# Accumulating scatters, later block sums and reordered first loads in an attention and mixture-of-experts kernel

## The chip, the cores and the metric

The kernel runs on one core of a Trainium2 chip. The metric is the device time of one launch in microseconds. Engines are PE (TensorE), DVE (VectorE), ACT (ScalarE), POOL (GpSimd) and SP (SyncE, which here only issues DMAs).

## The reference

The input x holds 2 sequences of 2048 tokens with 512 features, in fp32. What is computed:

```
xn  = layernorm(x)                                  # no gain or bias
Q, K, V = xn@Wq+bq, xn@Wk+bk, xn@Wv+bv              # 16 query heads, 2 key/value heads, 32 wide
attn = causal_softmax(Q K^T / sqrt(32)) V           # 8 query heads per key/value head
a   = attn @ Wo + bo
s   = softmax(xn @ gate_w)                          # 8 experts; the two largest s are kept, not renormalised
routed = sum over the two experts e of s_e * (silu(xn@w_gate[e]) * (xn@w_up[e])) @ w_down[e]   # 352 wide
shared = (silu(xn@sw_gate) * (xn@sw_up)) @ sw_down                                             # 704 wide
out = x + a + routed + shared
```

## The kernel before, in words

Every fp32 operand of a large product is split into a high part (fp32r, written by ACT) and a low part (what is left, written by DVE or POOL); a product is three matmuls, high x high, high x low, low x high. Tokens lie in 32 tiles of 128 rows, 8 batches of four tiles. The kernel is four blocks of code, each with one instruction stream per engine; the streams are joined by semaphores alone, and an engine runs its stream in order. There is no scheduler at run time.

**A, projections and shared expert.** Weights come through `raw`, a ring of three pieces (L212 to L241 on SP). ACT writes the high parts in the order: input weights `hi_in`, first x tiles `upper_x`, shared gate/up weights `hi_gu`, shared down weights `hi_dn`; then it goes through the batches. DVE writes the low parts of the input weights and of two gate/up pieces, POOL those of the other two gate/up pieces (L313) and of the down weights (L318). For each batch PE makes four groups of query columns, keys, values and the gate (L691), then the shared expert's gate and up (six chunks `c`), and the down product (L775) for four tiles, whose first tile waits until the low parts of all chunks of h are there (`h_lo`, written by POOL at L341). DVE does layernorm statistics for the next batch beside chunks 0 to 3 and normalises at chunk 3. The shared expert's result with residual and bias goes to `y_scratch`, normalised rows to `xn_scratch`, queries and keys to scratch tensors in column form. Near the end each token's two experts are chosen, and its slot in a list sorted by expert is computed; an expert's slots are padded to whole tiles of 128.

**B, attention.** There are 8 units (a sequence and a group of four query heads) of four query blocks of 512 queries: 32 blocks `b`. A block is a run of steps `g`, one key tile of 128 each; the last four steps are on the diagonal and masked, steps before them are full. For each step PE makes scores for four heads (L1274), ACT takes the exponential (L1137) into one of eight buffers, and PE adds the product with the values (`weigh`, L1289). The exponent's maximum is subtracted inside the score product, as two extra rows of the queries: for that, `pieces` of a block two ahead compute all scores once more (PE L1252), DVE takes their maxima (L1171 to L1181), `fin` closes them (L1195 to L1206) and SP writes them into the rows with 8 small DMAs (`set_max`, L1047). For the denominator POOL adds up the exponentials of full steps (`prob_sum`, L1093); after the block's last step PE sums with a matrix of ones over the four diagonal steps (L1302) and over `prob_sum` (L1307), DVE inverts (L1213 to L1219), and POOL multiplies the block's output (L1101). `layout(g)` writes the order of PE's work in a step: pieces, three of the next step's scores, `weigh`, the block's `sums` if it ends here, the fourth score; `spread_over_steps` deals the pieces over the steps by `main_time`, an estimate of a step's length. Between additions POOL scatters each token's number to its slots (L1113, indirect DMA).

**C, routed experts.** The slots are 72 tiles; I call the work on one a visit. POOL copies the slot's tokens into an index (L1420) and gathers the rows of `xn_scratch` into one of two buffers `xg` (L1422), two visits ahead; it waits only for the transposes that read the buffer last. PE, in visit t: transposes of h of t-1 (L1561), gate/up product of t (L1569), transposes of x of t+1 (L1551), y product of t-1 (L1582). The expert is read from a table, and its weights, all loaded once, are split again in each visit by ACT and DVE. ACT splits the down weights (L1466, after the y product that read the last ones) and then copies y to `ye` (L1493). SP stores `ye` to `slot_out_scratch` (L1409), in its stream behind the loads of all experts' weights.

**D, output.** For each token tile POOL gathers the rows of its two experts (L1653, L1657), PE multiplies attention by Wo (L1673), DVE adds `y_scratch` (L1697) and the two rows times their weights (L1701, L1707), and ACT stores the tile (L1725).

Of the kernel before, what the change touches and what calls it, by code (L numbers as in the profile page):

```python
# [7 lines left out]
AX = mybir.AxisListType  # L8
# [4 lines left out]
P = 128  # L13
# [4 lines left out]
def layer_kernel(nc, x, Wq, bq, Wk, bk, Wv, bv, Wo, bo, gate_w, w_gate, w_up, w_down,  # L18
# [13 lines left out]
    SLOT_TILES = 2 * B * T // P + E  # L32
# [16 lines left out]
    xn_d = dram("xn_scratch", (TILES * P, D))  # L49
    qT_d = dram("q_columns_scratch", (2, D, B * T))  # L50
    kT_d = dram("k_columns_scratch", (2, KV, B * T))
    y_d = dram("y_scratch", (TILES, P, D))
    slot_d = dram("slot_token_scratch", (SLOT_TILES * P, 1), I32)
    ys_d = dram("slot_out_scratch", (SLOT_TILES * P, D))
    at_d = dram("attention_scratch", (B * GROUPS, P, T))
    ys_t = ys_d.rearrange("(t p) d -> t p d", p=P)
# [19 lines left out]
    with outer:  # L76
# [7 lines left out]
        slot_of = keep("slot_of", [P, 2, TILES], I32)  # L84
        token = keep("token", [P, TILES], I32)
        row_i = keep("row_i", [P, 2, 2, TILES], I32)
        weight_of = keep("weight_of", [P, 2, TILES])
        expert_of = keep("expert_of", [P, SLOT_TILES], I32)
        slot_token = keep("slot_token", [P, SLOT_TILES], I32)


        with ExitStack() as ctx:
# [14 lines left out]
            raw = sb("raw", [P, 3, GU])  # L107
# [28 lines left out]
            def table(piece, at):  # L136

                return raw[:, piece, at:at + TILES * E].rearrange("p (t e) -> p t e", e=E)

            TE = TILES * E  # L140
            score, tmp, both = table(0, 0), table(0, TE), table(0, 2 * TE)
            chosen = raw[:, 0, 3 * TE:5 * TE].rearrange("p (c t e) -> p c t e", c=2, e=E)
            left = table(1, 0)
# [5 lines left out]
            zero_slots = sb("zero_slots", [P, SLOT_TILES], I32)  # L149
# [3 lines left out]
            owner = xs[:, 0:2, :].rearrange("p a n -> p (a n)")[:, 0:E * SLOT_TILES].rearrange(  # L153
                "p (e s) -> p e s", e=E)
# [12 lines left out]
            gu_lo_pool = sem("gu_lo_pool")  # L167
# [39 lines left out]
            def _(sp):  # L207
# [5 lines left out]
                def load_raw(piece, parts):  # L213

                    if piece < 2 * DK + 1:
                        wait(sp, raw_read, piece - 2)
                    else:
                        sp.wait_ge(gu_lo_pool, piece - 2 * DK)
# [15 lines left out]
                for c in range(0, SC, 2):  # L234
                    parts = [((0, D), sw_down[c * P:(c + 1) * P, :])]
                    if c + 1 < FULL:
                        parts += [((D, 2 * D), sw_down[(c + 1) * P:(c + 2) * P, :])]
                    else:
                        parts += [((D, 2 * D, 0), sw_down[FULL * P:HS, :]),
                                  ((D, 2 * D, S_REST), sw_down[FULL * P:HS, :])]  # L240
                    load_raw(2 * DK + c // 2, parts)  # L241
# [10 lines left out]
                def store_y(t):  # L252
                    sp.wait_ge(y_done, t + 1)
                    sp.dma_start(y_d[t], y_sb[:, t % 2]).then_inc(y_stored[t % 2], 16)
# [3 lines left out]
                for i in range(BATCHES):  # L258
# [12 lines left out]
                    sp.dma_start(kT_d[1, :, cols], kT_l[KV:2 * KV, :].bitcast(F32)).then_inc(k_stored, 16)  # L271
                    load_xr(TB * i)
# [5 lines left out]
                    for t in range(TB * i, TB * (i + 1)):  # L278
                        store_y(t)
                        if t + 2 < TB * (i + 1):  # L280
                            load_xr(t + 2)
                sp.wait_ge(xn_stored, 16 * BATCHES)
# [7 lines left out]
            def _(pool):  # L290
                for g in range(GROUPS):
# [9 lines left out]
                                   base=0, channel_multiplier=1).then_inc(consts, 1)  # L301
                pool.memset(all_ones[:], 0.0).then_inc(made, 1)
# [8 lines left out]
                for c in range(2, DK):  # L311
                    pool.wait_ge(gu_hi, c + 1)
                    pool.tensor_tensor(gu_l[:, c, :], raw[:, (DK + c) % 3, :], gu_h[:, c, :], ALU.subtract  # L313
                                       ).then_inc(gu_lo_pool, 1)
# [11 lines left out]
                pool.iota(token[:], [[P, TILES]], base=0, channel_multiplier=1).then_inc(made, 1)  # L326
                pool.memset(all_ones[:], 1.0).then_inc(made, 1)
                pool.memset(zeros[:], 0.0).then_inc(made, 1)
                pool.memset(zero_slots[:], 0).then_inc(made, 1)
                pool.wait_ge(made, 8)  # L330
                pool.affine_select(out=earlier[:], in_=all_ones[:], pattern=[[1, P]], compare_op=ALU.is_gt, fill=0.0,
                                   base=0, channel_multiplier=-1).then_inc(made, 1)
                pool.dma_start(slot_d.rearrange("(p t) o -> p (t o)", p=P), zero_slots[:]).then_inc(cleared, 16)
# [16 lines left out]
            def _(act):  # L350
# [30 lines left out]
                for c in range(0, SC, 2):  # L381
                    hi_dn(c)
# [21 lines left out]
                for i in range(BATCHES):  # L404
                    base = OUTS * i
                    for g in range(GROUPS):
                        act.wait_ge(out_done, base + g + 1)
                        m = GROUPS * i + g
                        if m >= 2:
# [12 lines left out]
                                   ).then_inc(kv_act, 1)  # L422
                    for c in range(SC):
# [11 lines left out]
            def _(dve):  # L435
# [55 lines left out]
                for c in range(2):  # L491
                    lower_in(c)
                lower_x(0, 0)
                lower_in(2)
                lower_x(0, 1)
                lower_in(3)
                lower_x(0, 2)
                lower_x(0, 3)
                for c in range(2):
# [3 lines left out]
                    dve.wait_ge(gu_lo, c + 1)  # L503
                    dve.sem_inc(raw_read, 1)
# [83 lines left out]
                for i in range(BATCHES):  # L588
# [17 lines left out]
                    for c in range(SC):  # L606
# [4 lines left out]
                        if c == 0:  # L611
                            wait(dve, h_last, i)
# [1148 lines left out]
```

## Time and profile before

| | us |
|---|---|
| three runs | 2497.02, 2503.48, 2507.7 (median 2503.48) |
| the profiled execution's own time | 2506.19 |
| its span, first to last instruction | 2503.8 |
| PE busy | 2221.7 (89% of the span) |
| DVE busy | 1566.9 (63%) |
| ACT busy | 1246.2 (50%) |
| POOL busy | 1178.7 (47%) |
| mean granted clock of PE | 0.941 |

The stages run one after another: A from 0 to about 580 us, B to about 1838, C to about 2372, D to the end. A share of busy time over the whole span mixes these stages, so the rows below are mostly taken from one of them.

### The profile page before, as it was taken

To read this page: it belongs to the slowest core of one execution; us is meant where nothing else is said; L and a number is where in the kernel's file an instruction comes from. 1 tells how busy PE (TensorE), PEld (TensorE's weight loads), DVE (VectorE), ACT (ScalarE), POOL (GpSimd) and SP (SyncE) were. 2 spreads that over 40 slices of the span, in tenths; PEclk is the share of its full clock that TensorE was granted. 3 is DMA by queue.
4 is the path that set the end of the run, shared out by engine and by line. 5 is a ranking of instruction groups with operands and counts; after the bars stand their busy time and mean duration, and the time that the engine had idled before them with its cause. 6 is when DMAs were issued, how large, how long until landed. Compare 5 with 4: busy or idle time off the path is not lost. (4 is left out here: it accounts for less than half of the span.)

```text
span 2503.8 us, 38737 instructions
## 1 busy us (share of the span) xinstructions
PE 2221.7 (89%) x12420; PEld 1559.1 (62%) x12420; DVE 1566.9 (63%) x2826; ACT 1246.2 (50%) x2349; POOL 1178.7 (47%) x608
## 2 busy tenths in 40 slices
PE   5999999993988998989899898989746999999887
PEld 4777777772554555545455454545335999999765
DVE  3333333343776675767677676756046999999777
ACT  3221222220345554645566464556536999999721
POOL 3111111110258596778959596786741222222166
PEclk9999999996689999999999999989977999999999
DMA  6322232226001102101210200000064222222299
GB/s 194 106 93 89 88 101 93 80 72 151 13 18 35 35 19 48 35 18 35 48 35 19 52 18 22 6 9 10 10 220 140 79 78 75 78 79 78 79 349 319
DMA packets 122761, 195.52 MB, mean 78 GB/s; under 512 B 23856, under 2 KB 48432, under 8 KB 122256
## 3 DMA queue, kind: packets, MB, share of 16 engines
q1 hardware_dynamic: 104768, 149.49, 20.0%
q0 software_dynamic: 13264, 36.04, 4.6%
q10 hardware_dynamic: 4608, 8.39, 0.9%
q8 instruction: 75, 1.23, 0.2%
q14 instruction: 46, 0.38, 0.1%
HBM read 121.95 MB, written 71.37 MB: 77 GB/s over the span
## 5 line engine op out<-in xcount | busy, mean ns | idle before, releaser
L1093 POOL TENSOR_TENSOR prob_sum<-prob_sum,probs 128x2048 f32<-128x2048 f32 x168 | 768.6, 4575 | 346.1 <-ACT probs L1137 331.1
L1137 ACT ACTIVATE probs<-p_sc 128x512 f32<-128x512 f32 (+3 forms) x1184 | 564.5, 529 | 453.9 <-PE p_sc L1277 290.8
L1274 PE MATMUL p_sc<-q_stack,keys 98*128 98x512 f32 (+3 forms) x1280 | 476.5, 407 | 33.1 <-DMA q_stack<-max_T 30.3
L1252 PE MATMUL p_prep<-keys,q_stack 96*128 96x512 f32 (+3 forms) x1280 | 401.7, 398 | 59.1 <-DVE chunk_max L1171 24.3
L1274 PEld LDWEIGHTS p_sc<-q_stack,keys 98*128 98x128 f32 x1280 | 235.8, 194 | 320.5 <-ACT probs L1137 226.4
L1171 DVE TENSOR_REDUCE chunk_max<-p_prep 128x1 f32<-128x1024 f32 x256 | 304.0, 1217 | 91.6 <-PE p_prep L1252 91.4
L1174 DVE CUSTOM_DVE_ANT_0 masked_scores<-p_prep,masked_tail 128x640 f32<-128x640 f32 (+3 forms) x256 | 253.5, 1020 | 124.4 <-PE p_prep L1252 124.2
L1252 PEld LDWEIGHTS p_prep<-keys,q_stack 96*128 96x128 f32 x1280 | 231.1, 201 | 126.7 <-DVE chunk_max L1171 42.2
L1289 PE MATMUL p_o<-probs,v_all 128*32 128x512 f32 (+3 forms) x2368 | 282.3, 550 | 0.4 <-ACT probs L1137 0.4
L1509 DVE TENSOR_TENSOR gu_lr<-w_gu,gu_hr 128x704 fp32r<-128x704 f32 x288 | 243.2, 886 | 15.0 <-issue 11.0
L1458 ACT ACTIVATE gu_hr<-w_gu 128x704 fp32r x288 | 210.7, 783 | 3.4 <-PE p_ur L1569 2.4
L341 POOL TENSOR_TENSOR hT_l<-hf,hT_h 128x512 fp32r<-128x512 f32 x40 | 51.5, 1288 | 334.6 <-ACT hT_h L402 334.6
L1420 POOL COPY index<-slot_token 128x1 int32 (+1 forms) x72 | 38.1, 529 | 338.9 <-PE p_xr L1551 196.1
L1181 DVE CUSTOM_DVE_ANT_0 masked_scores<-p_prep,masked_tail 128x128 f32<-128x128 f32 (+3 forms) x256 | 112.9, 486 | 63.2 <-PE p_prep L1252 63.1
L691 PE MATMUL p_out<-xT_h,gu_h 128*128 128x512 f32 x352 | 140.4, 399 | 0.0
L691 PE MATMUL p_out<-xT_h,gu_l 128*128 128x512 f32 x352 | 139.5, 396 | 0.0
L691 PE MATMUL p_out<-xT_l,gu_h 128*128 128x512 f32 x352 | 139.5, 396 | 0.0
L1518 DVE TENSOR_TENSOR dn_lr<-w_dn,dn_hr 128x512 fp32r<-128x512 f32 (+1 forms) x216 | 135.7, 684 | 2.6 <-ACT dn_hr L1466 2.4
L1213 DVE STREAM_TRANSPOSE sum_T<-p_prep 128x512 f32<-128x512 f32 x32 | 22.9, 717 | 173.1 <-PE p_prep L1307 164.3
L1466 ACT ACTIVATE dn_hr<-w_dn 128x512 fp32r (+1 forms) x216 | 120.5, 622 | 20.3 <-PE p_yr L1582 20.3
L617 DVE TENSOR_TENSOR hf<-p_out,act_g 128x512 f32<-128x512 f32 (+1 forms) x48 | 33.1, 691 | 147.0 <-PE p_out L691 137.4
L1277 PE MATMUL p_sc<-masked_below_diagonal,ident_r 128*128 128x128 f32 x512 | 122.8, 246 | 0.0
(201 smaller groups left out, 4153.7 us busy)
## 6 DMA issues: line engine op xcount, KB each, us to landing
q_stack<-q_columns_scratch SPq DMA_DIRECT2D x96, 256.0 KB, 4.8
slot_out_scratch<-ye SPq DMA_DIRECT2D x72, 256.0 KB, 2.0
xs<-in_L_attn_x SPq DMA_DIRECT2D x8, 1024.0 KB, 7.8
xn_scratch<-xn SPq DMA_DIRECT2D x8, 1024.0 KB, 5.2
q_columns_scratch<-qT_h SPq DMA_DIRECT2D x32, 256.0 KB, 2.0
q_columns_scratch<-qT_l SPq DMA_DIRECT2D x32, 256.0 KB, 2.0
xr<-in_L_attn_x SPq DMA_DIRECT2D x32, 256.0 KB, 2.9
y_scratch<-y_sb SPq DMA_DIRECT2D x32, 256.0 KB, 2.0
```

What stands on the lines that cost most here:

```text
L691: ins = pe.matmul(dst, w_(c), x_[:, c, :], start=(c == 0 and j == 0), stop=(c == DK - 1 and j == 2))
L1093: pool.tensor_tensor(prob_sum[:, b % 2], prob_sum[:, b % 2], probs_of(g), ALU.add).then_inc(added, 1)
L1137: act.activation(probs_of(g)[:, h_, q0:QB], p_sc[:, n % SC_BANKS, q0:QB], ACT.Exp, scale=SCALE).then_inc(exp_done, 1)
L1171: dve.tensor_reduce(chunk_max[:, b % 2, at:at + 1], bank, AX.X, ALU.max).then_inc(x_read, 1)
L1174: dve.tensor_tensor_reduce(out=masked_scores[:, n % 2, 0:cols], in0=bank[:, 0:cols], in1=mask[:, 2 * QB - cols:2 * QB], scale=1.0, scalar= ...
L1252: return pe.matmul(bank[:, at:at + cols], q_stack[0:KROWS, u % 2, qb, h_, t * P:(t + 1) * P], k_[:, k0:k0 + cols], start=True, stop=True)
L1274: ins = pe.matmul(bank[:, q0:QB], keys[:, u // 2 % 2, kt * P:(kt + 1) * P], q_stack[:, u % 2, qb, h_, q0:QB], start=True, stop=full(g))
L1277: ins = pe.matmul(bank[:, q0:q0 + P], ident_r[:], above_r[:], start=False, stop=True)
L1289: ins = pe.matmul(p_o[h_ * DH:(h_ + 1) * DH, q0:QB], v_, probs_of(g)[:, h_, q0:QB], start=(kt == 0), stop=end_of_block(g))
L1458: act.activation(gu_h[:, c], w_gu[:, bass.ds(e, 1), c].rearrange("p a b n -> p (a b) n"), ACT.Copy).then_inc(gu_hi, 1)
L1509: dve.tensor_tensor(gu_l[:, c], w_gu[:, bass.ds(e, 1), c].rearrange("p a b n -> p (a b) n"), gu_h[:, c], ALU.subtract).then_inc(gu_lo, 1)
L1518: dve.tensor_tensor(dn_l[0:r, c, :], w_dn[0:r, bass.ds(e, 1), c, :].rearrange("p a n -> p (a n)"), dn_h[0:r, c, :], ALU.subtract).then_inc ...
```

## The change

A. The loads, high parts and low parts of the first weights are interleaved with those of the first x tiles and, for gate/up, with batch 0's query groups; all gate/up low parts are on DVE; the down weights are loaded after batch 0's k stores and split ahead of batch 0's first silu. Statistics are taken two tiles per chunk, normalising comes at chunk 2. The down product of a batch's first tile waits chunk by chunk. Routing tables lie in `xs`, not in `raw`; in `raw`'s space lie the keys of the first pair and the queries of the first block, which SP loads at the end of the batch before the last. A slot's record is now a pair of token and weight, and `xn_scratch` and `y_scratch` have 128 rows more, of zeros, to which empty slots point.

B. SP loads queries 1 and 2, then sets the maxima of block 0, then loads the rest. The last full step of a block is summed by PE with the diagonal steps, not added by POOL. The sums of a block stand after `weigh` of the next block's first step. `fin` is four reductions. `weigh_out` and `take_out` come a step or a head later.

C. 71 slot tiles. `ye` has two buffers and is scaled by the slot's weight. SP's store goes; POOL adds `ye` into `y_scratch` by an accumulating indirect DMA (`give`). POOL's stream is unrolled.

D. The gathers and weighted adds go; DVE adds the Wo product and `y_scratch` in one operation. Wo is loaded and split in four pieces, and the stream is unrolled.

The core of the diff:

```diff
-    SLOT_TILES = 2 * B * T // P + E
+    SLOT_TILES = 2 * B * T // P + E - 1
...
-                for c in range(DK):
-                    hi_in(c)
-                for t in range(TB):
-                    upper_x(0, t)
-                for c in range(DK):
-                    hi_gu(c)
-                for c in range(0, SC, 2):
-                    hi_dn(c)
+                hi_in(0)
+                hi_in(1)
+                upper_x(0, 0)
+                upper_x(0, 1)
+                hi_in(2)
+                upper_x(0, 2)
+                hi_in(3)
+                upper_x(0, 3)
...
                     for g in range(GROUPS):
+                        if i == 0:
+                            hi_gu(g)
...
+                    for c in range(0, SC, 2):
+                        if i == 0:
+                            hi_dn(c)
                     for c in range(SC):
                         silu(i, c)
...
-                        if t == 0:
-                            pe.wait_ge(h_lo, FULL * (i + 1))
                         for c in range(FULL):
+                            if t == 0:
+                                pe.wait_ge(h_lo, FULL * i + c + 1)
...
+                out_ = gap[0] + next_[0:1] + gap[1] + next_[1:2] + gap[2] + next_[2:3] + [("weigh", g)]
+                if g > 1 and end_of_block(g - 1):
+                    out_.append(("sums", block_of(g - 1)))
+                if g + 1 == NG:
+                    out_.append(("sums", block_of(g)))
+                out_ += next_[3:4]
...
-                load_k(0)
-                for b in range(2 * NQB):
+                load_q(1)
+                load_q(2)
+                set_max(0)
+                for b in range(3, 2 * NQB):
                     load_q(b)
                 load_k(1)
-                set_max(0)
...
-                    dve.tensor_scalar(hi, rows, -1.0, None, ALU.mult).then_inc(fin_step, 1)
+                    dve.tensor_reduce(hi, pair[:, :, 0:1], AX.X, ALU.max).then_inc(fin_step, 1)
...
-                    for j, g in enumerate(range(last - 4, last)):
+                    for g in range(last - 5 if more else last - 4, last):
...
-                with sp.Fori(0, SLOT_TILES) as t:
-                    sp.wait_ge(y_out, t + 1)
-                    sp.dma_start(tile(ys_t, t), ye[:]).then_inc(y_stored, 16)
...
+                def gather(t):
+
+                    wait(pool, xT_done, t - 1)
+                    pool.indirect_dma_start(xg[:, t % 2], None, xn_d, bass.IndirectOffsetOnAxis(slot[:, t, 0:1], 0)
+                                            ).then_inc(gathered[t % 2], 16)
+
+                def give(t):
+
+                    pool.wait_ge(y_out, t + 1)
+                    wait(pool, y_stored, 16 * t)
+                    pool.indirect_dma_start(y_d, bass.IndirectOffsetOnAxis(slot[:, t, 0:1], 0), ye[:, t % 2], None,
+                                            compute_op=ALU.add).then_inc(y_stored, 16)
+
+                gather(0)
+                gather(1)
+                for t in range(SLOT_TILES):
+                    if t + 2 < SLOT_TILES:
+                        gather(t + 2)
+                    give(t)
...
-                        act.activation(ye[:], p_y[:], ACT.Copy).then_inc(y_out, 1)
+                        act.activation(ye[:, 1 - k], p_y[:], ACT.Copy, scale=slot_weight[:, bass.ds(t - 1, 1)]
+                                       ).then_inc(y_out, 1)
...
+                    dve.tensor_tensor(acc[:, k, :], p_a[:, t % 2], y_in[:, k], ALU.add).then_inc(out_done, 1)
```

## Rows read from the trace of the kernel before

**Rows 1.** Busy time by stretch: A, B, C, D; columns in the first line.

```profile
core 0: us, PE busy (x) PEld busy (x) DVE busy (x) ACT busy (x) POOL busy (x), PEclk, DMA share, GB/s
0.00:580.00 580.00, 536.55 (x2308) 424.32 (x2308) 212.91 (x471) 134.40 (x210) 112.06 (x100) 0.98 0.31 101
624.00:1812.00 1188.00, 1082.67 (x6824) 599.66 (x6823) 774.57 (x1465) 634.43 (x1312) 854.46 (x259) 0.94 0.11 25
1852.00:2371.00 519.00, 490.69 (x2871) 454.52 (x2870) 472.45 (x716) 450.64 (x788) 107.77 (x138) 0.97 0.30 97
2371.00:2504.00 133.00, 99.91 (x384) 73.19 (x384) 90.48 (x129) 22.02 (x33) 82.36 (x96) 0.92 0.96 325
```

**Rows 2.** Waits, whole span: waiting line, releaser, us in total, times, longest.

```profile
PE p_prep L1307 <- POOL prob_sum L1093: 65.2, 14, 14.7
...
PE p_prep L1252 <- DVE chunk_max L1171: 24.3, 39, 1.9
...
PE p_dn L775 <- POOL hT_l L341: 14.3, 8, 2.0
...
PE p_out L691 <- DVE qT_l L593: 6.0, 1, 6.0
...
ACT ye L1493 <- DMA slot_out_scratch<-ye: 24.7, 1, 24.7
```

**Rows 3.** Timeline of PE, first 45 us: start, duration, line, [idle before].

```profile
25.19 0.80 PE L691 MATMUL p_out<-xT_h,in_h 128*128 128x512 f32 x1 [1.41 <-DVE xT_l L478]
...
44.08 0.79 PE L691 MATMUL p_out<-xT_h,in_h 128*128 128x512 f32 x1 [6.04 <-DVE qT_l L593]
```

**Rows 4.** Busy time in stretches of 2 us around one hole in A.

```profile
152.00:154.00 2.00, 0.25 (x1) 0.28 (x2) 0.69 (x1) 1.16 (x3) 1.26 (x1) 1.00 1.04 366
154.00:156.00 2.00, 2.00 (x7) 1.57 (x7) 1.62 (x3) 1.40 (x3) 0.00 (x0) 0.62 0.85 203
156.00:158.00 2.00, 2.00 (x7) 1.55 (x6) 0.36 (x1) 0.00 (x0) 0.00 (x0) 0.52 1.03 394
```

**Rows 5.** Timeline of the start of B, PE and SP's queue.

```profile
592.64 2.41 PE L1252 MATMUL p_prep<-keys,q_stack 96*128 96x128 f32 x6 [13.90 <-DMA q_stack<-q_columns_scratch]
...
603.74 5.04 SPq L1047 DMA_DIRECT2D q_stack<-max_T  x8
623.59 0.79 PE L1274 MATMUL p_sc<-q_stack,keys 98*128 98x512 f32 x1 [22.28 <-DMA q_stack<-max_T]
```

**Rows 6.** Groups of instructions by line: busy us, mean ns, idle before.

```profile
L1093 POOL TENSOR_TENSOR prob_sum<-prob_sum,probs 128x2048 f32<-128x2048 f32 x168 | 768.6, 4575 | 346.1 <-ACT probs L1137 331.1
...
L1198 DVE TENSOR_SCALAR max_aug<-row_max 128x16 fp32r<-128x16 f32 x32 | 49.4, 1545 | 1.1
```

**Rows 7.** Timeline at the end of one block of B.

```profile
1241.05 2.36 PE L1302 MATMUL p_prep<-probs,ones_v 128*32 128x512 f32 x32
...
1249.84 0.98 POOL L1113 DMA_INDIRECT slot_token_scratch<-token,row_i  x1 [0.15 <-issue]
1251.13 0.97 POOL L1113 DMA_INDIRECT slot_token_scratch<-token,row_i  x1 [0.30 <-issue]
```

**Rows 8.** Timeline of one visit of C.

```profile
2107.28 0.40 PE L1582 MATMUL p_yr<-dn_hr,hT_lr 96*128 96x512 f32 x1
...
2107.81 1.67 ACT L1466 ACTIVATE dn_hr<-w_dn 128x512 fp32r x3 [0.25 <-PE p_yr L1582]
...
2109.39 0.58 ACT L1493 ACTIVATE ye<-p_yr 128x512 f32<-128x512 f32 x1
...
2111.74 0.60 PE L1551 MATMUL p_xr<-ident,xg 128*128 128x128 f32 x4
...
2114.05 0.40 PE L1582 MATMUL p_yr<-dn_hr,hT_lr 96*128 96x512 f32 x1
```

**Rows 9.** The tile xg: its gathers' time from issue to landing.

```profile
DMA to landing us min/median/max: 3.2/3.4/10.3
```

More of the change, by code:

```diff
@@ L422, in _ @@
                                    ).then_inc(kv_act, 1)
+                    for c in range(0, SC, 2):
+                        if i == 0:
+                            hi_dn(c)
                     for c in range(SC):
@@ L809, in layer_kernel, with keys, queries @@
             SC_BANKS = 3
+            def keys(u):
+                return (k_early, k_other)[u // 2 % 2]
+            def queries(b):
+                n = b % (2 * NQB)
+                return q_rest[:, n - 1] if n else q_early
             p_sc = ctx.enter_context(nc.psum_tensor("p_sc", [P, SC_BANKS, QB], F32))
@@ L874, in layer_kernel @@
             for g in range(NG):
-                if full(g) and not head_of_block(g):
+                if full(g) and full(g + 1) and not head_of_block(g):
                     adds += 1
@@ L1273, in scores @@
                     bank = p_sc[:, n % SC_BANKS]
-                    ins = pe.matmul(bank[:, q0:QB], keys[:, u // 2 % 2, kt * P:(kt + 1) * P],
-                                    q_stack[:, u % 2, qb, h_, q0:QB], start=True, stop=full(g))
+                    ins = pe.matmul(bank[:, q0:QB], keys(u)[:, kt * P:(kt + 1) * P],
+                                    queries(block_of(g))[:, h_, q0:QB], start=True, stop=full(g))
                     if not full(g):
@@ new lines, in _ @@
+                for t in range(TILES):
+                    k = t % RING
+                    wait(sp, at_lo, t - RING + 1)
+                    sp.dma_start(at[:, k], at_d[t // KT * GROUPS:(t // KT + 1) * GROUPS, :,
+                                                t % KT * P:(t % KT + 1) * P].rearrange("g p q -> p g q")
+                                 ).then_inc(at_loaded[k], 16)
+                    wait(sp, out_done, t - RING + 1)
+                    sp.dma_start(y_in[:, k], y_t[t]).then_inc(y_loaded[k], 16)
@@ L1688, in _ @@
-                lower(0, 0)
-                def body(t, k):
-                    if not (isinstance(t, int) and t + 1 == TILES):
-                        lower(t + 1, (k + 1) % RING)
-                    s_ = k % 2
+                    dve.tensor_tensor(at_l[:, t % 2], at[:, t % RING], at_h[:, t % 2], ALU.subtract
+                                      ).then_inc(at_lo, 1)
+                for g in range(GROUPS):
+                    dve.wait_ge(wo_hi, g + 1)
+                    dve.tensor_tensor(wo_l[:, g, :], wo[:, g, :], wo_h[:, g, :], ALU.subtract).then_inc(wo_lo, 1)
+                    if g == 0:
+                        lower(0)
@@ L1727, in body, with upper @@
-                def body(t, k):
-                    upper(t, k)
-                    if beyond(t, 2):
-                        store(t - 2, k)
-                rounds(act, body)
-                for t in (TILES - 2, TILES - 1):
-                    store(t, t % RING)
+                def upper(t):
+                    act.wait_ge(at_loaded[t % RING], 16 * (t // RING + 1))
+                    wait(act, a_done, t - 1)
+                    act.activation(at_h[:, t % 2], at[:, t % RING], ACT.Copy).then_inc(at_hi, 1)
@@ new lines, in store @@
+                def store(t):
+                    act.wait_ge(out_done, t + 1)
+                    act.dma_start(ot[t], acc[:, t % RING, :]).then_inc(out_stored[t % RING], 16)
+                for g in range(GROUPS):
+                    act.wait_ge(wo_loaded, 16 * GROUPS)
+                    act.activation(wo_h[:, g, :], wo[:, g, :], ACT.Copy).then_inc(wo_hi, 1)
+                    if g == 0:
+                        upper(0)
+                for t in range(TILES):
+                    if t + 1 < TILES:
+                        upper(t + 1)
+                    if t >= 1:
+                        store(t - 1)
```

332 lines of the change are left out of this document (141 added, 191 removed).

## The prediction

> **What bounds the kernel now.** I read the busy time by stage first [rows 1]. Its four stretches are the projections and the shared expert (A), attention (B), the routed experts (C) and the output stage (D). TensorE (PE) is busy 93%, 91%, 95% and 75% of them, no other engine over 72% except in C, where DVE and ACT follow PE closely. So A to C are PE chains with holes, and in D the DMA share is 0.96: there the bound is bytes. Then the waits by line [rows 2]: the holes have names. In B it is the sums of a block (L1307), which wait 65.2 us in 14 places for POOL's running sum of probabilities; in A the down product waits 8 times for the low part of h; in C one 24.7 us stall of ye behind its own store. A hole costs more than its length: before 154 PE was idle for most of two microseconds, and in the four after it the granted clock was 0.62 and 0.52, which is the lower level, 1.2 GHz, for most of them [rows 4]. That is 0.38 x 2 + 0.48 x 2 = 1.7 us lost behind a hole of about 2 us. Last I read one visit of C on all engines [rows 8], because the change reorders POOL there.
>
> **The change part by part.** The sum is made against the profiled execution, 2506.2 us (span 2503.8 and 2.4 around it); it lies 2.7 above the median of the runs, 2503.5, and I take that off at the end.
>
> *A, 34 saved.* The weights for the shared expert's down product no longer stand on ACT ahead of batch 0's projections, so the 6.0 us hole before the product at 44.08 goes [rows 2, 3], with 2 of low clock behind it. Interleaving the first weights with the first x tiles brings the first product forward from 25.19; I take 4 (0 to 8: PE still has to transpose four tiles first). What is late next is the first silu, which now waits for three dn conversions on ACT: +2. SP issues the dn weights behind batch 0's k stores, and the residual rows that queue behind them are wanted later than these weights. The gate/up low parts move from POOL to DVE, which is busy 213 of 580 us, so that is hidden; were it not, four subtractions would be late once, in batch 0. Waiting for h chunk by chunk takes away the 14.3 us of L775 [rows 2] and, at 1.7 behind each of 8 holes, up to 14 of low clock, of which I take 10. Sum: -6 -2 -4 +2 -14 -10 = -34 (bounds -15 to -44; all of PE's idle time in this stretch is 43). The loads of the first keys and queries go onto SP in the last batches, where its share of DMA is 0.31: nothing.
>
> *B, 92 saved.* (1) Start. Scores begin at 623.59 after 22.3 us of waiting for maxima that SP issues as 8 DMAs at 603.74, and the first piece waited 13.9 us for queries; between lie seven query loads and the next keys on the same SP queue [rows 5]. With keys and queries loaded early and the maxima ahead of all but two loads, I take 18 of the 36 (10 to 30). (2) Block sums. POOL makes 168 additions of 4.575 us [rows 6]. 24 of them go, the last one of every block that has full steps, and the sums come one visit later. The 13 waits other than the longest (14.7, at the end) are 50.5 us, 3.9 each; one addition less is 4.6 and a visit is more than 2, so I take 47 of them, and 4 of the last one. At 1.7 for each of 14 holes the clock gives back 24. (3) Four more matmuls of 512 columns in 24 blocks: the diagonal sums, 5120 columns, take 2.36 us [rows 7], so 2048 columns 0.94, together +22; PE is the bound, so nothing hides them. (4) The maxima's closing step: L1198, a 128x16 operation, takes 1.545 us on average [rows 6], and PE waits 24.3 us for DVE at L1252 [rows 2]. Reductions in its place: I take 20, bounds 0 and 24. One tensor operation more per block is hidden, as DVE idles a third of B. (5) -1 for the rest. Sum: -18 -47 -4 -24 +22 -20 -1 = -92 (bounds -40 to -140).
>
> The row on the diagonal sums shows 32-column matmuls that cost 2.36 us for 5120 columns, which is one after another at 2.4 GHz. The Trainium skill ("TensorEngine Tiling (Array Packing)", Theoretical Speedup) says products with 32 output columns or fewer can run up to four times as fast when packed side by side. By that, item (3) would be about +6, an estimate from that page; this trace doesn't show such packing in the sums, and I go by the row.
>
> *D, 26 saved.* The stretch of 133 us moves 325 GB/s, 43 MB [rows 1]: attention, y and the output at 8.4 MB each, and 16.8 MB of gathered expert rows. Without the gathers 26 MB at that rate are 80 us, less than PE's 99.9. So PE becomes the bound: 100 and about 7 to begin, 107 (bounds 100 to 123).
>
> *C, 284 lost.* One visit fewer (71 for 72): -6.8, as a visit now repeats after 2114.05 - 2107.28 = 6.77 us [rows 8]. The 24.7 us stall goes, since ye no longer waits for a store behind SP's weight loads; but gathers land as late as 10.3 us while the weights load [rows 9], so I take 8. The join to D gets +2, for the last scatter.
>
> The term that decides is POOL's new order: gather(0), gather(1), then gather(t+2), give(t) for each t. POOL runs in order, so gather(t+2) stands behind give(t-1), and this waits for y_out, the end of ye(t-1). PE transposes x(t+2) just ahead of the y product of visit t. So each visit's y product waits for a gather that waits for the y product before it. The length of that circle in rows: y product ends at 2107.28 + 0.40 = 2107.68; three dn_hr conversions and ye end at 2109.97, 2.29 later [rows 8]; issuing the scatter costs POOL 0.97 and the next instruction starts 0.30 after it, as two indirect DMAs in a row do [rows 7], so 1.27; the gather lands 3.4 from its issue [rows 9]; from the transposes at 2111.74 to the end of the next y product at 2114.45 are 2.71 [rows 8]. 2.29 + 1.27 + 3.4 + 2.71 = 9.67, and 0.3 for four hand-overs and the scale that ye now takes: 10.0 us in place of 6.77. PE would want x 4.06 us after Y (2111.74), and it comes 7.3 after. While PE idles these 3.2 us, DVE and ACT have nothing to do that shortens the circle: dn_hr waits for Y itself.
>
> Then the clock: a hole of 3.2 us in each visit is longer than the one of [rows 4], which cost 1.7. The slow stretch begins with transposes and the y product, which lie on the circle. I take 1.3 (0 to 3.5): 11.3 us. The first visits, until the weights are in, are bound by loading anyway; 66 are gated: 66 x (11.3 - 6.77) = +299. Sum of C: -7 -8 +2 +299 = +286, of which the scatters' own DMA time is none, bounded below.
>
> **Total.** 2506.2 - 34 - 92 - 26 + 286 = 2640; less 2.7 is 2637, and I say 2640.
>
> **Rivals.**
> R1, the gaps in C don't lower the clock: the circle is 10.0, 66 x 3.23 = 213, so 86 less: 2554. For it: PE is busy for two thirds of each visit. Against: [rows 4].
>
> R2, the scatter's data delays the gather behind it in the same queue. 256 KB read, 256 KB of y read, 256 KB written, at the 325 GB/s of D [rows 1], are 2.4 us; if the gather lands that much later in each visit, 66 x 2.4 = +158: 2798. For it: both are POOL's indirect DMAs, issued 1.27 us apart, where now a gather has that queue to itself; the 10.3 us landing shows that a gather can be held up. Against: C's DMA share is 0.30. The Trainium skill ("DMA: Bandwidth & Descriptors", Queues, rings and completion order) says that descriptors of a ring are taken in ring order, and that the count which reports completion lands only after the earlier writes of that DMA engine. By that rule R2 holds at least in part; no row here shows a gather behind a scatter of this size.
>
> R3, on the other side: the clock. If PE holds 2.4 GHz all through the 1188 us of B [rows 1] once the sums' holes are gone, B falls to its work, 1083 x 0.94 + 22 = 1040, which saves 148 where I have 74 (92 less the start's 18); and if PE holds it in C too, visits are at R1's 10.0. Then 2554 - 74 = 2480. R1 alone is 48 above 2506, so this turns faster once B gives 48 more than I take. Against: the 39 short holes before L1252 stay in part [rows 2], and so does what they do to the clock. That the gather stays hidden altogether (visits of 6.77, 2340) I all but exclude: 2.29 + 0.97 alone is 3.3 of the 4.06, and the fastest landing is 3.2 [rows 9].
>
> R4, the attention gains don't come, as POOL stays late (the sums wait for it one visit later): 70 more, 2710.
>
> **How the numbers follow.** My forecast (own range 2590 to 2700) 0.55; R1 0.17; R2 0.13; R3 with the hidden gather 0.09; R4 0.06. The range goes from 2540, just below R1, to 2800, R2. About 0.5% (12 us) is what a measurement of this kernel can tell from no change. Faster 0.09, same 0.03, slower 0.88.
>
> **What would show it.** In C: PE's wait at the x transposes for the gather in nearly every visit, some 3 us, a period of 11 between y products, POOL waiting for ye ahead of each give, and a granted clock well below 0.97. In B: the wait of the sums for POOL near zero, scores before 610, clock above 0.94. In D: PE busy over 90%. Wrong if gathers land before PE wants them, or if C keeps 6.8 us a visit.

## The result and the profile after

The changed kernel takes 2806 us (four runs, 2804 to 2807) against 2505: a ratio of 1.121 (95% interval 1.118 to 1.124). The forecast of slower held; the time lies 6 us above the top of the range of 2540 to 2800, and 166 us above the forecast of 2640 (the sum's 2637, rounded). The profiled execution has a span of 2805.3, 301.5 more than before.

By stage, after; the columns are those of [rows 1], which it answers:

```profile
0.00:555.00 555.00, 525.96 (x2308) 417.50 (x2308) 208.97 (x473) 134.17 (x210) 107.96 (x103) 0.99 0.34 110
579.00:1690.00 1111.00, 1066.27 (x6935) 592.69 (x6936) 735.11 (x1496) 624.82 (x1302) 743.30 (x235) 0.97 0.14 32
1735.00:2690.00 955.00, 626.83 (x2814) 545.00 (x2813) 487.92 (x704) 450.59 (x775) 181.47 (x138) 0.76 0.25 51
2701.00:2805.30 104.30, 89.65 (x384) 73.68 (x384) 46.68 (x68) 22.30 (x36) 0.00 (x0) 0.92 0.84 252
```

A, B and D are shorter and fuller than before. C alone has grown: PE is busy 66% of it, at a granted clock of 0.76 where it was 0.97. For the time of each stage I use four marks. The first score is at 623.59 before [rows 5] and at 578.85 after; the marks between B and C (the first gather) and between C and D (the first Wo product) stand in these lines, the first from the view of the tile xg, the second from the timeline, before:

```profile
L1422 POOL DMA_INDIRECT xg<-xn_scratch,index x72: 961/970/4442, 1838.8 to 2344.0; - x72
```

```profile
2383.86 0.77 PE L1673 MATMUL p_a<-wo_h,at_h 128*128 128x512 f32 x1 [13.81 <-DVE at_l L1686]
```

and after, with the first product of A, which answers [rows 3], and the first score, which answers [rows 5]:

```profile
20.29 0.79 PE L722 MATMUL p_out<-xT_h,in_h 128*128 128x512 f32 x1 [2.72 <-DVE xT_l L505]
...
578.85 0.80 PE L1320 MATMUL p_sc<-q_early,k_early 98*128 98x512 f32 x1 [8.52 <-DMA q_early<-max_T]
...
2712.42 0.79 PE L1678 MATMUL p_a<-wo_h,at_h 128*128 128x512 f32 x1 [18.80 <-DVE at_l L1686]
```

| from, to | before | after | difference | forecast |
|---|---|---|---|---|
| start to first score (A, start of B) | 623.6 | 578.9 | -44.7 | -34 - 18 = -52 |
| to the first gather (B) | 1215.2 | 1140.1 | -75 | -92 + 18 = -74 |
| to the first Wo product (C and its join) | 545.1 | 993.4 | +448 | +286 |
| to the end (D) | 119.9 | 92.9 | -27 | -26 |

(The first gather after is at 1719.0.) Nearly the whole miss is in C, which is 162 us above its forecast; A with the start of B is 7 above. The waits after, in the columns of [rows 2]:

```profile
PE p_xr L1594 <- DMA xg<-xn_scratch,slot_token_and_weight: 340.8, 69, 16.8
...
PE p_prep L1298 <- DVE chunk_max L1213: 18.4, 34, 1.2
...
PE p_prep L1355 <- POOL prob_sum L1134: 10.7, 7, 9.3
...
PE p_out L722 <- ACT act_g L417: 8.6, 1, 8.6
...
POOL y_scratch L1468 <- ACT ye L1535: 763.5, 71, 19.4
```

The sums' 65.2 us are 10.7; the down product's 14.3 are gone. In their place PE waits 69 times for a gather, and POOL waits 71 times for ye, ahead of the scatter that the gather stands behind. One visit, which answers [rows 8]:

```profile
2201.80 0.47 PE L1625 MATMUL p_yr<-dn_hr,hT_lr 96*128 96x512 f32 x1
...
2203.98 0.67 ACT L1535 ACTIVATE ye<-p_yr,slot_token_and_weight 128x512 f32<-128x512 f32 x1
...
2204.93 1.59 POOL L1468 DMA_INDIRECT y_scratch<-ye,slot_token_and_weight  x1 [10.82 <-ACT ye L1535]
...
2206.82 1.01 POOL L1461 DMA_INDIRECT xg<-xn_scratch,slot_token_and_weight  x1 [0.30 <-issue]
...
2211.07 1.12 PE L1594 MATMUL p_xr<-ident,xg 128*128 128x128 f32 x4 [4.65 <-DMA xg<-xn_scratch,slot_token_and_weight]
...
2215.40 0.49 PE L1625 MATMUL p_yr<-dn_hr,hT_lr 96*128 96x512 f32 x1
```

The circle of the prediction can be read off it. The y product ends at 2202.27; ye ends 2.38 later; the gather is issued 2.17 after that (a hand-over of 0.28, the scatter's 1.59, a gap of 0.30); the transposes begin 4.25 after the gather's issue; the y product ends 4.82 after the transposes begin, at 2215.89. Together 13.62 us, where the forecast had 11.3. Around the same hole, stretches of 2 us in the columns of [rows 4]:

```profile
2206.00:2208.00 2.00, 0.42 (x3) 0.13 (x1) 1.92 (x3) 0.85 (x2) 1.52 (x2) 1.00 0.52 41
2208.00:2210.00 2.00, 0.00 (x0) 0.00 (x0) 0.20 (x1) 0.00 (x0) 0.00 (x0) 0.69 0.86 193
2210.00:2212.00 2.00, 0.93 (x5) 0.93 (x6) 0.00 (x0) 0.00 (x0) 0.00 (x0) 0.50 0.07 29
2212.00:2214.00 2.00, 2.00 (x6) 1.61 (x6) 1.05 (x2) 1.77 (x3) 0.00 (x0) 0.50 0.00 0
2214.00:2216.00 2.00, 2.00 (x9) 1.51 (x8) 1.34 (x2) 0.18 (x1) 0.00 (x0) 0.60 0.00 0
```

The clock falls within the hole, and the transposes and nearly all of the y product run at 0.5, which is 1.2 GHz.

### The profile page after: what moved, and what is told of

Read it like the earlier page. It is cut to its first block and busy times, and to the rows that moved or that the text cites. A ratio compares the mean times of both kernels' runs of the same rounds, so it can differ in the third digit from the quotient of the medians.

```text
span 2805.3 us, 37451 instructions
## 1 busy us (share of the span) xinstructions
PE 2333.9 (83%) x12572; PEld 1644.6 (59%) x12572; DVE 1496.8 (53%) x2790; ACT 1241.7 (44%) x2341; POOL 1059.0 (38%) x489
## 5 line engine op out<-in xcount | busy, mean ns | idle before, releaser
L1134 POOL TENSOR_TENSOR prob_sum<-prob_sum,probs 128x2048 f32<-128x2048 f32 x144 | 660.5, 4587 | 367.2 <-ACT probs L1179 354.6
L1468 POOL DMA_INDIRECT y_scratch<-ye,slot_token_and_weight x71 | 113.7, 1602 | 763.5 <-ACT ye L1535 763.5
L1594 PE MATMUL p_xr<-ident,xg 128*128 128x128 f32 x284 | 78.2, 430 | 340.8 <-DMA xg<-xn_scratch,slot_token_and_weight 340.8
L1594 PEld LDWEIGHTS p_xr<-ident,xg 128*128 128x128 f32 x284 | 50.4, 215 | 362.1 <-DMA xg<-xn_scratch,slot_token_and_weight 362.0
L1320 PE MATMUL p_sc<-q_rest,k_other 98*128 98x512 f32 (+3 forms) x608 | 221.5, 405 | 8.2 <-DMA q_rest<-max_T 5.7
L1320 PE MATMUL p_sc<-q_rest,k_early 98*128 98x512 f32 (+3 forms) x608 | 223.8, 401 | 0.0
L1298 PE MATMUL p_prep<-k_early,q_rest 96*128 96x512 f32 (+2 forms) x608 | 194.7, 405 | 18.1 <-DVE chunk_max L1213 9.5
L1298 PE MATMUL p_prep<-k_other,q_rest 96*128 96x512 f32 (+2 forms) x608 | 181.8, 380 | 14.7 <-DVE chunk_max L1213 9.0
L1320 PEld LDWEIGHTS p_sc<-q_rest,k_other 98*128 98x128 f32 x608 | 108.1, 190 | 134.0 <-ACT probs L1179 104.1
L1320 PEld LDWEIGHTS p_sc<-q_rest,k_early 98*128 98x128 f32 x608 | 109.0, 190 | 120.0 <-ACT probs L1179 95.7
L722 PE MATMUL p_out<-xT_h,gu_h 128*128 128x512 f32 x352 | 141.5, 402 | 10.3 <-ACT act_g L417 8.6
```

What stands on the lines that cost most here:

```text
L722: ins = pe.matmul(dst, w_(c), x_[:, c, :], start=(c == 0 and j == 0), stop=(c == DK - 1 and j == 2))
L1134: pool.tensor_tensor(prob_sum[:, b % 2], prob_sum[:, b % 2], probs_of(g), ALU.add).then_inc(added, 1)
L1298: return pe.matmul(bank[:, at:at + cols], q_[0:KROWS, h_, t * P:(t + 1) * P], k_[0:KROWS, k0:k0 + cols], start=True, stop=True)
L1320: ins = pe.matmul(bank[:, q0:QB], keys(u)[:, kt * P:(kt + 1) * P], queries(block_of(g))[:, h_, q0:QB], start=True, stop=full(g))
L1594: ins = pe.transpose(p_x[:, c, :], xg[:, k, c * P:(c + 1) * P], ident[:])
```

## The experiments

The first four vary C of the changed kernel. A visit's mean length is worked out from the first and last start of x's transposes over 70 visits, so it takes in the first visits, which also wait for weights. For the changed kernel, from the view of the tile xg:

```profile
L1594 PE MATMUL p_xr<-ident,xg x284: 271/421/478, 1726.1 to 2675.9; 128*128 128x128 f32 x142
...
DMA to landing us min/median/max: 3.9/4.2/7.7
```

(2675.9 - 1726.1) / 70 = 13.57 us, and gathers land 4.2 us after their issue, not 3.4 [rows 9].

### e1: the scatter one visit later

```diff
                     if t + 2 < SLOT_TILES:
                         gather(t + 2)
-                    give(t)
+                    if t >= 1:
+                        give(t - 1)
+                give(SLOT_TILES - 1)
```

> Only POOL's order in C differs from the changed kernel: give(t-1) stands behind gather(t+2), where give(t) stood, so a gather is behind a scatter whose ye was ready one visit earlier. Theory (the circle): the gather is free of the y product just before it, visits go back from 13.6 to about 6.8 us, 66 of them give back 449, and the time is 2340 to 2380. Rival (the scatters load POOL's DMA queue, or the transfers crowd the gathers): each gather still lands behind a scatter, visits stay above 9 us and the time above 2500.

Measured: 2339 us (2336 to 2340), a ratio to the kernel before of 0.934 (0.930 to 0.937). The same view:

```profile
L1596 PE MATMUL p_xr<-ident,xg x284: 271/272/473, 1724.5 to 2207.5; 128*128 128x128 f32 x142
...
DMA to landing us min/median/max: 4.0/4.3/8.0
```

Visits are 6.90 us, PE's clock in C is 1.00, and the time is what the theory of the circle gave (2340 at its lower end). The landing has not got shorter: 4.3 us with the same scatters in the same queue. It has got harmless, as there is a visit of time for it. So the rival, that the scatters' transfers crowd the gathers, is out as a cause that would be enough by itself: they do land later behind a scatter (3.4 before [rows 9]), but without the wait for the newest ye that costs nothing. This version is faster than both kernels; e5 to e10 are built on it.

### e2: scatters that write in place of adding

```diff
-                    pool.indirect_dma_start(y_d, bass.IndirectOffsetOnAxis(slot[:, t, 0:1], 0), ye[:, t % 2], None,
-                                            compute_op=ALU.add).then_inc(y_stored, 16)
+                    pool.indirect_dma_start(y_d, bass.IndirectOffsetOnAxis(slot[:, t, 0:1], 0), ye[:, t % 2], None).then_inc(y_stored, 16)
```

> The scatter writes its rows in place of adding them, all else as in the changed kernel; left out: the additions to y. Theory A (adding is what makes the scatter dear): issuing it falls from 1.59 to 0.97 us and the gather behind it lands 3.4 after its issue in place of 4.2; visits about 12.2, the time about 2710. Theory B (any transfer of 256 KB ahead in the queue does it): the issue falls to 0.97, the landing stays at 4.2; visits about 13.0, the time about 2765. Theory C (neither): 13.6 and 2806.

Measured: 2703 us in one run, so theory A's time. First the view of the tile xg, then that of the tile y_scratch:

```profile
L1593 PE MATMUL p_xr<-ident,xg x284: 270/421/478, 1724.7 to 2575.4; 128*128 128x128 f32 x142
...
L1461 POOL DMA_INDIRECT xg<-xn_scratch,slot_token_and_weight x71: 952/1583/1595, 1717.7 to 2570.9; - x71
...
DMA to landing us min/median/max: 3.3/4.0/7.4
```

```profile
L1468 POOL DMA_INDIRECT y_scratch<-ye,slot_token_and_weight x71: 967/1003/1635, 1746.3 to 2593.7; - x71
```

Visits are 12.15 us, 1.42 less. But it did not come in theory A's way. The scatter's issue fell from 1.59 to 1.00 as expected; the gather's own issue behind it rose from 1.01 to 1.58, and it lands 4.0 after its start. From the end of its issue that is 2.4, as before the change (3.4 - 0.97), against 3.2 behind an adding scatter (4.2 - 1.01). The two issues together are 2.6 us in both kernels, so adding costs about 0.8 us between the two issues and the gather's landing, and the rest of the 1.42 goes with the clock: its mean in C rose from 0.76 to 0.84. The second issue takes 0.6 longer here because of DVE:

```profile
2193.63 0.89 DVE L1551 TENSOR_TENSOR gu_lr<-w_gu,gu_hr 128x704 fp32r<-128x704 f32 x1 [0.46 <-ACT gu_hr L1499]
...
2193.79 1.58 POOL L1461 DMA_INDIRECT xg<-xn_scratch,slot_token_and_weight  x1 [0.30 <-issue]
```

It begins 0.16 us into a subtraction on DVE and ends 0.85 after the subtraction does (2195.37 and 2194.52). So do all 68 gathers of this run that begin within a tensor_tensor of DVE, 0.85 to 0.90 after its end. In the changed kernel POOL comes later, and mostly meets only the last 0.15 us of such a subtraction.

### e3: the wait without the scatter

```diff
                     pool.wait_ge(y_out, t + 1)
-                    wait(pool, y_stored, 16 * t)
+                    if t < SLOT_TILES - 1:
+                        return
                     pool.indirect_dma_start(y_d, bass.IndirectOffsetOnAxis(slot[:, t, 0:1], 0), ye[:, t % 2], None,
                                             compute_op=ALU.add).then_inc(y_stored, 16)
```

(ACT's wait for the scatter of two visits ago goes as well, and POOL's last wait is for one scatter. Only the last tile's result is added to y.)

> POOL still waits for ye of each visit ahead of the next gather, but scatters nothing except for the last tile; left out: all expert outputs but that tile's. Theory (the circle, its wait alone): 2.4 to the end of ye, 0.3, a gather landing in 3.4 and 2.7 to 4.8 from the transposes to the end of the y product: visits of 8.8 (clock held) to 10.9 (clock low on that stretch), the time 2480 to 2620. If the scatter and not the wait is the cause: visits of 6.8 and 2350.

Measured: 2534 us in one run.

```profile
L1593 PE MATMUL p_xr<-ident,xg x284: 272/273/477, 1725.3 to 2405.4; 128*128 128x128 f32 x142
...
DMA to landing us min/median/max: 3.2/3.4/7.9
```

Visits are 9.72 us, within the 8.8 to 10.9 of the circle, where e1 has 6.90: the wait alone, with nothing sent, takes back all that the other stages gained, and this run is about 30 us above the kernel before. The landing is back at 3.4. Three visits of its timeline:

```profile
2199.85 0.66 PE L1593 MATMUL p_xr<-ident,xg 128*128 128x128 f32 x4 [1.92 <-DMA xg<-xn_scratch,slot_token_and_weight]
...
2203.17 0.63 PE L1624 MATMUL p_yr<-dn_hr,hT_lr 96*128 96x512 f32 x1
...
2209.82 0.66 PE L1593 MATMUL p_xr<-ident,xg 128*128 128x128 f32 x4 [1.48 <-DMA xg<-xn_scratch,slot_token_and_weight]
...
2212.18 0.39 PE L1624 MATMUL p_yr<-dn_hr,hT_lr 96*128 96x512 f32 x1
...
2218.78 0.66 PE L1593 MATMUL p_xr<-ident,xg 128*128 128x128 f32 x4 [2.04 <-DMA xg<-xn_scratch,slot_token_and_weight]
...
2221.12 0.40 PE L1624 MATMUL p_yr<-dn_hr,hT_lr 96*128 96x512 f32 x1
```

Behind a hole of 1.92 us the way to the end of the y product is 3.95 us (2203.80 - 2199.85); behind one of 1.48 it is 2.75, as at full clock, and behind one of 2.04 it is 2.74. So the length of a hole alone does not tell what it costs: in the visits from 1950 on, holes of 1.8 to 2.1 us stand ahead of ways anywhere from 2.74 to 4.33 us.

### e4: the hole filled

```diff
+                    if after and before:
+                        for _ in range(18):
+                            pe.matmul(p_fill[:], ident_r[:], above_r[:].unsqueeze(1).to_broadcast([P, 4, P]),
+                                      start=True, stop=True)
                     if after:
                         transpose_x(t + 1, 1 - k)
```

> PE makes 18 products of constants (512 columns each, about 4.2 us at 2.4 GHz) between the gate/up product and the transposes of each visit, in the time in which it now waits for the gather. Theory (low clock behind the hole costs 2.1 us on the circle): the granted clock in C goes from 0.76 to near 1, from the transposes to the end of the y product are 2.7 us in place of 4.8, visits about 11.5 in place of 13.6, the time about 2660. Rival (the clock is low for another reason, or these products make it lower): visits of 13.6 or more, 2806 or more.

Measured: 2678 us in one run, 128 less than the changed kernel, although PE does more.

```profile
L1595 PE MATMUL p_xr<-ident,xg x284: 271/273/476, 1722.5 to 2549.0; 128*128 128x128 f32 x142
...
DMA to landing us min/median/max: 3.9/4.2/8.1
```

```profile
2197.94 0.66 PE L1595 MATMUL p_xr<-ident,xg 128*128 128x128 f32 x4 [0.80 <-DMA xg<-xn_scratch,slot_token_and_weight]
...
2200.30 0.39 PE L1630 MATMUL p_yr<-dn_hr,hT_lr 96*128 96x512 f32 x1
```

Visits are 11.81 us, 1.76 less, and the granted clock in C is 1.00 in place of 0.76. The way from the transposes to the end of the y product is 2.75 us (2200.69 - 2197.94) in place of 4.82, the 2.1 that were expected; the landing is still 4.2, and the scatter's issue is 0.1 longer. So low clock is worth about 1.8 us of each visit, and the rival falls.

### e5, e6, e7: the parts of B, each undone on e1

In e5:

```diff
-                if g > 1 and end_of_block(g - 1):
-                    out_.append(("sums", block_of(g - 1)))
-                if g + 1 == NG:
+                if end_of_block(g):
                     out_.append(("sums", block_of(g)))
```

In e6:

```diff
-                if full(g) and full(g + 1) and not head_of_block(g):
+                if full(g) and not head_of_block(g):
...
-                        for g in range(last - 5 if more else last - 4, last):
+                        for g in range(last - 4, last):
```

In e7 (the low part in the same way, as before the change):

```diff
-                    dve.tensor_reduce(hi, pair[:, :, 0:1], AX.X, ALU.max).then_inc(fin_step, 1)
+                    dve.tensor_scalar(hi, rows, -1.0, None, ALU.mult).then_inc(fin_step, 1)
```

> On e1 (2339 us), the sums of a block stand again right after the last step's value products, as before the change; PE still sums the last full step. Theory 1 (the addition that POOL no longer makes is what removed the sums' waits; they were 3.9 us each and the addition takes 4.6): within 10 us of e1. Theory 2 (the later visit removed them): some 13 waits of 3 to 4 us come back, with the low clock behind them, 2390 to 2415.

> On e1, POOL adds the last full step of a block again (168 additions) and PE makes 96 matmuls fewer; the sums stay one visit later. Theory 1 (the addition that went is what counts): waits come back, 14 of about 4 us with their low clock, against 22 us of matmuls saved: 2370 to 2400. Theory 2 (the later visit alone covers POOL): no wait comes back and the matmuls are saved: 2315 to 2330, faster than e1.

> On e1, the closing of the maxima as before the change: one reduction, a tensor_scalar and a scalar_tensor_tensor. Theory (the tensor_scalar waited for POOL's additions, and PE behind it): L1198's mean goes back from a fraction of a microsecond to about 1.5 us, PE's wait for the maxima grows, +20 (0 to 24): 2340 to 2363. Rival (the maxima are two blocks ahead and nobody waits): within 5 of e1.

Measured: e5 2371 us (2364 to 2384, ratio to the kernel before 0.947, 0.939 to 0.956), e6 2401 (2400 to 2402; 0.957, 0.950 to 0.965), e7 2369 (2365 to 2374; 0.945, 0.938 to 0.953), where e1 has 2339 (0.934, 0.930 to 0.937). The waits of PE that moved, of e5, e6 and e7 in turn:

```profile
PE p_prep L1353 <- POOL prob_sum L1132: 31.0, 8, 9.3
```

```profile
PE p_prep L1355 <- POOL prob_sum L1134: 54.2, 8, 14.8
```

```profile
PE p_prep L1295 <- DVE chunk_max L1213: 28.5, 40, 1.9
```

e5 lies between its theories: 20 of the 65 us of waiting come back, and with the clock 31 us. In e6 44 of them do, and 61 us although PE makes 96 matmuls fewer. So e6 lies at the top of its theory 1, and neither part is enough alone; in time, giving POOL its addition back costs about twice what undoing the later visit does: in e6 the sums wait 54.2 us in 8 places even one visit later, so POOL, with 168 additions, falls behind by more than a visit covers. e7 is 30 us slower, 6 above the top of what was expected. The mean of the 128x16 tensor_scalar is 1.12 us there, and 0.17 for the reduction in its place in e1:

```profile
L1240 DVE TENSOR_SCALAR max_aug<-max_pair 128x16 fp32r<-128x16 f32 x32 | 35.9, 1123 | 1.1
```

```profile
L1240 DVE TENSOR_REDUCE max_aug<-max_pair 128x16 fp32r<-128x16 f32 x32 | 5.5, 171 | 1.1
```

With equal shapes, the difference is not work but waiting, as one of e7's 32 shows beside POOL's addition:

```profile
733.08 4.62 POOL L1134 TENSOR_TENSOR prob_sum<-prob_sum,probs 128x2048 f32<-128x2048 f32 x1
```

```profile
735.48 2.26 DVE L1240 TENSOR_SCALAR max_aug<-max_pair 128x16 fp32r<-128x16 f32 x1
```

It ends 0.04 us after the addition (737.74 and 737.70). So do all 15 that meet an addition, after 0.43 to 4.56 us; the other 17 take 0.17 to 0.32. The reduction never takes over 0.18, although as many of its 32 meet an addition. The Trainium skill ("SBUF — State Buffer", Who interferes with whom) says that a tensor_scalar on DVE may use the port pair that it shares with GpSimd, which one of the two then holds for its whole instruction, and that a tensor_reduce never does on trn2; these rows agree.

### e8, e9, e10: the down product in A, on e1

In e8 and e10:

```diff
+                        if t == 0:
+                            pe.wait_ge(h_lo, FULL * (i + 1))
                         for c in range(FULL):
-                            if t == 0:
-                                pe.wait_ge(h_lo, FULL * i + c + 1)
```

In e9 and e10:

```diff
-                        if more and c < 2:
-                            statistics(i + 1, 2 * c)
-                            statistics(i + 1, 2 * c + 1)
-                        if more and c == 2:
+                        if more and c < 4:
+                            statistics(i + 1, c)
+                        if more and c == 3:
                             normalise(i + 1)
```

> On e1, the down product of a batch's first tile waits for all chunks of h again. Theory (the chunk-wise wait took away 8 holes of 1.8 us and about 10 us of low clock behind them): +24, 2363. Rival (the product then waits for the last chunk anyway, a little later): within 5 of e1.

> On e1, layernorm of the next batch stands on DVE as before the change: statistics one tile per chunk in chunks 0 to 3, the normalising at chunk 3. Theory N (the normalising, 7.2 us of DVE work ahead of the last two chunks of h in the trace of before, made h late): with the chunk-wise wait kept the down product can begin on the early chunks, so part of the 8 holes comes back: 2340 to 2358. Theory W (the chunk-wise wait alone would have done it): within 3 us of e1.

> On e1, both as before the change: layernorm's place and the wait for all chunks of h. Theory: the 8 holes of 1.8 us at the down product return, with their low clock, in either case (each part alone was enough to remove them, or the normalising's place did it): 14 to 24 above e1, 2353 to 2363. Rival (the holes went for another reason, such as the first loads): within 3 us of e1.

Measured: e8 2338 us (2336 to 2339), e9 2341 (2337 to 2342), e10 2362 (2359 to 2368; ratio 0.943, 0.939 to 0.947). PE's wait at the down product in e8 and in e10:

```profile
PE p_dn L806 <- POOL hT_l L363: 0.2, 1, 0.2
```

```profile
PE p_dn L805 <- POOL hT_l L363: 14.4, 8, 2.0
```

Either part of the change alone does all of it (e9 fits its theory W, e10 its theory); only with both undone do the 8 holes return, 14.4 us as before the change [rows 2], and with the clock behind them cost 23. My theory for e8 fell: the chunk-wise wait is not what saved these microseconds in the changed kernel, or not it alone.

## Why the prediction was wrong, and where it held

**The mechanism held, its price did not.** That gather(t+2) stands behind give(t-1), that this makes a circle through each visit, and where PE then waits: shown by e1, in which nothing but POOL's order changes, and by e3, in which the wait alone is left. The step that failed is the term "11.3 us" per visit, which is 13.6. Its four pieces against the visit at 2201:

| piece | taken | measured | why |
|---|---|---|---|
| y product to the end of ye, with its hand-over | 2.29 | 2.38 + 0.28 | the scale adds 0.1; the 0.28 was in the 0.3 for hand-overs |
| issue of the scatter and the gap | 1.27 | 1.89 | 0.97 was the row of a scatter of token numbers; adding 2 KB rows takes 1.59 |
| gather, issue to transposes | 3.4 | 4.25 | behind an adding scatter it lands 4.2 after its issue |
| transposes to the end of the y product | 2.71 + 1.3 | 4.82 | nearly all of it runs at 1.2 GHz, +2.1 (e4) |

0.1 + 0.6 + 0.85 + 0.8 is 2.35 us a visit, and 155 over the prediction's 66 visits. Most of what is left of the 162 us by which C was missed is the join to D, for which +2 was taken: before, the last transposes begin at 2355.7 and the first Wo product 28.2 later, after the change 36.5 later (2712.42 - 2675.9).

```profile
L1551 PE MATMUL p_xr<-ident,xg x288: 270/272/476, 1845.6 to 2355.7; 128*128 128x128 f32 x144
```

The prediction took the clock's price from one hole of 2 us [rows 4], and then less than that row gave. With the longer issue and landing the hole is 4.65, and the fall covers nearly every product that lies on the circle. One hole was too little to take a price from, as e3 shows: there the holes of about 2 us cost from nothing to 1.6. And the pieces can't be taken one by one: e2, with 0.8 us less of issue and landing, got 1.42 back.

**The rivals.** R1, that the gaps leave the clock alone, is out: e4 gave 1.8 us a visit back by filling them. R2 had a grain of truth. The adding scatter delays the gather by 0.8 us, where R2 had 2.4, and by 0.6 more through its issue, which R2 did not have; forecast and R2 were not alternatives but the same circle, and their prices add up. The rule of ring order that stands there from the Trainium skill ("DMA: Bandwidth & Descriptors", Queues, rings and completion order) agrees with the later landing behind an adding scatter; behind the plain scatter of e2 the gather landed 2.4 us after its issue ended, like one alone, and the 0.6 by which that issue was longer is DVE's. So this delay goes with adding. R3 and the hidden gather did not come about here, but e1 is the hidden gather: I had 2340 for it, and it takes 2339. I excluded it for this order of POOL's stream, and it is one small edit away. R4 did not come: the sums' waits are 10.7 us.

**A and the start of B**: -44.7 for -52. First product 4.9 earlier (4 taken), the 6.0 us hole down to 1.7. "What is late next is the first silu, +2" was under-sized: PE waits 8.6 us for ACT's first silu (L722 on L417). ACT converts the down weights ahead of it, as the prediction said, but it also waits for them, 6.4 us for the first piece, 2.4 and 0.7 for the others:

```profile
49.34 1.06 ACT L387 ACTIVATE dn_h<-raw 128x1024 fp32r<-128x1024 f32 x1 [6.40 <-DMA raw<-in_L_ffn_sw_down]
```

The 24 us at the down product came as worked out, but I put them to the chunk-wise wait; e8 to e10 show that layernorm's new place on DVE, with the normalising a chunk earlier, is as good a cause.

**B after its start**: -75 for -74, which is partly luck. The three parts, undone one at a time, cost 31, 61 and 30 us. The first two undo the same waits, so they can't be added; the working gave these 71 with their clock, and the closing of the maxima 20 without it. If the latter is worth e7's 30, the rest gave about 10 less than was taken; no run measures the rest alone. The four more matmuls: in the timeline of after, the sums' part over the probabilities takes 3.19 us in place of 2.36 [rows 7], 0.83 more, for which 0.94 was taken from the row. 24 blocks of that are 20 us, so the term's size was right. The reading beside it was not. The prediction took the sums' 32-column matmuls for one after another; in the timeline of after, here from 1243.9 to 1244.0, four of 512 columns, each 0.59 us long, begin within 0.02 us of each other (the next four 0.43 later):

```profile
1243.95 0.61 PE L1349 MATMUL p_prep<-probs,ones_v 128*32 128x512 f32 x4
```

So these products are packed already, in agreement with the Trainium skill ("TensorEngine Tiling (Array Packing)", Theoretical Speedup). The 6 us of the prediction's estimate would have counted the packing twice. That columns over time come out near 2.4 GHz does not make them one after another: the profile has two matmuls for each product of the code (40 for 20 in a block), and no row shows why.

**D**: -27 for -26, and PE is the bound, as forecast: from the first Wo product on it is busy 89.65 of 92.9 us.

## What to carry to other kernels

Before an instruction is put on an in-order queue, ask for what it waits and what stands behind it: a prefetch behind a store of the newest result is no prefetch. Follow the circle once around, product to store to load to product, and compare it with the period; if it is longer, give the store a lag of one round, which here was an edit of three lines and saved 467 us. Price such a circle with every piece as it will be (the kind of DMA, its queue, PE's clock behind the hole that it makes), and the clock by a range: here it cost between nothing and 2.1 us a visit.

## What the runs showed of the hardware that was not expected

Issuing an indirect scatter that adds takes POOL 1.59 us, one that writes 1.00, for the same 128 rows of 2 KB; the DMA lands in 4.8 us against 2.8 (medians). Filling PE's hole with products that nobody reads made the kernel 128 us faster. A tensor_scalar of 0.17 us on DVE that met one of POOL's 4.6 us additions ended only with the addition, and an indirect DMA that POOL began to issue within a tensor_tensor of DVE was issued only 0.85 us after that ended.
